# Reordering a block of a sparse-expert pipeline: the next block's first choice of keys moved between two vector stages, one output stage moved ahead of a spread, weight one-hots written in halves

## The chip, the cores and the metric

The kernel runs on one core of one Trainium2 chip. The metric is the device time of one execution in microseconds (us), lower is better. The core has five engines with queues of their own: TensorE (PE in the profile; PEld is its weight load), VectorE (DVE), ScalarE (ACT), GpSimd (POOL) and SyncE (SP, which issues the transfers). Each engine runs its own program in order; semaphores tie them together.

## The reference, cut to what matters

64 images become 2304 tokens of 256 features. A first layer embeds patches, a recurrent gate and an MLP follow (the first third of the time, not touched here). The last layer is a product-key mixture of single experts, and all that is changed lies in it:

```python
sim = einsum('pbnhd,hkpd->pbnhk', q, keys)          # 8 heads, 2 x 64 keys
sx, ix = top_k(sim[0], 8); sy, iy = top_k(sim[1], 8)
scores, pk = top_k(sx[..., :, None] + sy[..., None, :], 8)   # 8 of 64 pairs
indices = take_along_axis(ix * 64 + iy, pk)         # 64 of 4096 experts per token
h = gelu_new(einsum('bnd,bnhkd->bnhk', x, down_embed[indices]))
h = softmax(scores) * h
out = einsum('bnhk,bnhkd->bnd', h, up_embed[indices])
```

## The kernel before, in words

The kernel never gathers expert rows. An expert's number is split into 128 x 32 places. For every token TensorE computes the activation of all 4096 experts densely (`down`), VectorE builds one-hot rows of the 64 chosen experts (`hots`), TensorE multiplies the one-hots into a 128 x 32 weight map per token (`spread`), VectorE multiplies activations and weight maps (`products`), and TensorE multiplies the result with all 4096 output rows (`up`).

The 18 tiles of 128 tokens are worked in NBLK = 9 blocks i = 0..8 of two tiles r = 0, 1; tile T = 2i + r. There is no scheduler: each engine's order is written out by hand. In a middle block the orders are, with the line of the definition in brackets:

- **VectorE** (`full_block` L1378): `products(i,0)` [L1320], eight products in chunks; `hots(2i+1)` [L1296]; `final(i-1,1)` [L1332], which adds an output tile to the residual; `products(i,1)`; then `choices(i)` [L1350] for the next block: `top_keys(2i+2)` [L1222], `top_pairs` [L1241], `final(i,0)`, `experts` [L1270], `top_keys(2i+3)`, `weights(2i+2)` [L1283], `top_pairs`, `experts`, `hots(2i+2)`, `weights(2i+3)`.
- **TensorE** (`full_block` L994): `spread(i,0)` [L925] in four units, each followed by a piece of `up(i-1,1)` [L941], with `turn_picks(i,1)` [L916] after the second; the rest of `up(i-1,1)`; `spread(i,1)` in four units with the pieces of the first eighth of `down(i+1)` [L830] between them; `up(i,0)` in two halves, each followed by a half of `sim(i+1,1)` [L901] (the scores against the keys); `down` pieces q = 1..7; `turn_picks(i+1,0)`; `down` pieces q = 8..15; `sim(i+2,0)`.
- **ScalarE** (`full_block` L691): `product_parts` [L650] casts each of VectorE's products to half precision; `copy_turned` [L614] and `copy_sims` [L628] bring transposed picks and scores out of bank 6; `gelus` [L643] takes the 16 `down` pieces out of two banks in turn; `split_features` [L637] follows the first gelu.
- **GpSimd** (`block_rests` L540): `product_rests(i,0)` and `product_rests(i,1)` [L531], the remainder of each cast; then `exps_step(2i+2)` [L514], whose power at L521 is the softmax's exponential; `split_features`; `exps_step(2i+3)`.
- **SyncE** [L403, L417] stores an output tile after its `final`, then loads the next residual and, once per block, the features two blocks ahead.

Four waits are used below; the change edits that of `spread` alone. `up(i,r)` begins with `pe.wait_ge(s_of, 2 * i + r + 2)` [L945]; `s_of` starts at 2 [L891] and each `final` adds one, so the stage of tile T waits until the `final` of tile T-1 is done. `down_piece(i,q)` begins with `pe.wait_ge(s_a, 16 * i + q + 1)` [L833]; `s_a` starts at 2 [L848] and each gelu adds one, so piece q waits for the gelu of piece q-2. `spread` waits for the one-hots (`s_oh`) [L928], and `turn_picks` for `weights` (`s_pk`). The four chunks that `products` may be ahead of GpSimd form a ring (`RING = 4`).

Of the kernel before, what the change touches and what calls it, by code (L numbers as in the profile page):

```python
# [85 lines left out]
TOPK_LINKS, HOT_LINKS = 13, 2  # L86
# [3 lines left out]
def vit_tower_kernel(nc, t):  # L90
    ctx = ExitStack()
    with ctx:
# [347 lines left out]
        def _(pool):  # L440
# [117 lines left out]
        def _(act):  # L558
# [122 lines left out]
            product_parts(0, 0, 0, 0, 4)  # L681
            copy_turned(1)
            product_parts(0, 0, 0, 4, 8)
            copy_sims(2, True)
            product_parts(0, 0, 1, 0, 8)
            copy_sims(3, True)
            split_features(feat_parts[0], 0, 32)
            copy_turned(2)
            copy_sims(4, True)

            def full_block(i, par, loads):  # L691
# [7 lines left out]
                if loads is not None:  # L699
                    split_features(feat_parts[par], par, loads)  # L700
                gelus(i + 1, other, 1, GATE)
                copy_turned(2 * i + 2)
                gelus(i + 1, other, GATE, BQ)
                if i + 2 < NBLK:
                    copy_sims(2 * i + 4, True)

            for i in range(1, NBLK - 2, 2):
                for n in range(2):
                    full_block(i + n, 1 - n, i * 8 + (24 if n == 0 else 40))
            full_block(NBLK - 2, 1, None)  # L710
            last = NBLK - 1
            product_parts(last, 0, 0, 0, 4)
            copy_turned(TILES - 1)
            product_parts(last, 0, 0, 4, 8)
            product_parts(last, 0, 1, 0, 8)
# [3 lines left out]
        def _(pe):  # L719
# [181 lines left out]
            def sim(i, par, r, n):  # L901

                turns = 2 * i - 1 if i > 1 and r == 0 else 2 * i
# [64 lines left out]

            spread(0, 0, 0)
            spread(0, 0, 1)  # L970
            turn_picks(0, 1, 4)
            spread(0, 0, 2)
            spread(0, 0, 3)
            for n in range(2):
                sim(1, 1, 0, n)
            for u in range(4):
                spread(0, 1, u)
            pe.wait_ge(s_up, 16)
            up(0, 0, 0, 0, EB)
            for n in range(2):  # L980
                sim(1, 1, 1, n)
            turn_picks(1, 0, 8)
            for n in range(2):
                sim(2, 0, 0, n)

            def first_spread(i, other, sim_halves):

                for u in range(4):
                    spread(i, 0, u)
                    up(i - 1, other, 1, u, u + 1)  # L990
                    if u == 1:
                        turn_picks(i, 1, sim_halves)

            def full_block(i, par):  # L994

                other = 1 - par
                first_spread(i, other, 4 * i + 6)
                up(i - 1, other, 1, 4, EB)
                for u in range(4):
                    spread(i, 1, u)  # L1000
                    down_piece(i + 1, feat_parts[other], 0, 3 * u, 3 * u + 3)
                up(i, par, 0, 0, 16)
                sim(i + 1, other, 1, 0)
                up(i, par, 0, 16, EB)
                sim(i + 1, other, 1, 1)
                down(i + 1, feat_parts[other], 1, GATE)
                turn_picks(i + 1, 0, 4 * i + 8)
                down(i + 1, feat_parts[other], GATE, BQ)
                if i + 2 < NBLK:
                    for n in range(2):  # L1010
                        sim(i + 2, par, 0, n)

            for i in range(1, NBLK - 2, 2):
                for n in range(2):
                    full_block(i + n, 1 - n)
            full_block(NBLK - 2, 1)
            last = NBLK - 1
            first_spread(last, 1, 4 * last + 4)
            up(last - 1, 1, 1, 4, EB)
            for u in range(4):  # L1020
                spread(last, 1, u)
            up(last, 0, 0, 0, EB)
            up(last, 0, 1, 0, EB)
# [3 lines left out]
        def _(dve):  # L1027
# [192 lines left out]
            per_tile = TOPK_LINKS + HOT_LINKS  # L1220
# [75 lines left out]
            def hots(T, lk):  # L1296
# [20 lines left out]
                lk(V.tensor_tensor(b_hi, b_lo, of_pick(wt_hi, EB), ALU.mult))  # L1317
                V.tensor_tensor(b_lo, b_lo, of_pick(wt_lo[:, :, :], EB), ALU.mult).then_inc(s_oh, 1)  # L1318
# [31 lines left out]
            def choices(i, lk):  # L1350

                top_keys(2 * i + 2, lk)
                top_pairs(0, lk)
                final(i, 0)
                experts(0, lk)
                top_keys(2 * i + 3, lk)
# [99 lines left out]
```

## Time and profile before

| what | value |
|---|---|
| median of 3 runs | 943.34 us (942.82 to 945.49) |
| profiled execution, its own time | 946.83 us |
| its span, first to last instruction | 945.0 us |
| mean granted TensorE clock | 0.939 of full speed |
| busy shares | TensorE 88%, VectorE 76%, GpSimd 50%, ScalarE 35% |
| first product of block 0 to the span's end | 368.8 to 945.0 us |

The profile is of one execution. A timeline line gives the start in us from the span's start, the duration, the engine, the line of the kernel, the operation with its operands and shapes, and in brackets how long the engine had been idle before it and what released it. Neighbouring equal instructions are merged (x4 is four of them). PEclk is the TensorE clock that was granted, as a share of full speed: 1.0 is 2.4 GHz, 0.5 is 1.2 GHz.

### The profile page before, as it was taken

The numbers are of one execution on the slowest core, as the hardware profiler recorded it, in microseconds if no ns is written. First come the engines' busy times: TensorE is split into PE (matmuls) and PEld (weight loads), VectorE is DVE, ScalarE is ACT, GpSimd is POOL, SyncE is SP. The second block draws the span as 40 slices with busy tenths as digits, with TensorE's granted clock in tenths as the row PEclk, the third lists the DMA queues.
The fourth block names the chain that finished last, engine by engine and source line by source line (L and its number), as shares of the span: only waits on it lengthen the run. The fifth ranks groups of instructions, "written<-read, shape, count | busy, mean of one in ns | idle before, by whom it ended". The sixth has DMA issues, their size and how long they took to land.

```text
span 945.0 us, 23194 instructions
## 1 busy us (share of the span) xinstructions
PE 834.1 (88%) x9504; PEld 652.7 (69%) x9504; DVE 714.4 (76%) x2361; ACT 330.1 (35%) x549; POOL 472.8 (50%) x247
## 2 busy tenths in 40 slices
PE   7989999989999795757897997997997988979878
PEld 5757788657788473525686776876875866867767
DVE  1766754686734567898897888988988988979980
ACT  0342320442222254213353444353353443534530
POOL 0122221042211037777676757757766866767571
PEclk9999999999999796678899998998998998999979
DMA  9900119200010400000000100000000000000000
GB/s 351 389 1 1 50 62 366 111 0 17 33 51 1 190 12 2 1 11 3 24 13 2 31 7 24 14 2 24 12 2 25 13 2 24 12 5 22 2 14 12
DMA packets 14258, 45.85 MB, mean 49 GB/s; under 512 B 1872, under 2 KB 10704, under 8 KB 12624
## 3 DMA queue, kind: packets, MB, share of 16 engines
q1 hardware_dynamic: 13152, 44.05, 12.3%
q8 instruction: 71, 1.16, 0.5%
q10 hardware_dynamic: 1008, 0.42, 0.2%
q14 instruction: 27, 0.22, 0.1%
HBM read 33.19 MB, written 11.27 MB: 47 GB/s over the span
## 4 chain that ended last, share of the span: by engine, by line
PE 58%; DVE 23%; issue 9%; POOL 7%; ACT 2%; DVEq 0%; POOLq 0%; ACTq 0%
PE ps L837 17%; PE ps L785 10%; PE ps L948 9%; PE ps L803 7%; DVE arena L1316 7%; POOL arena L536 6%; PE ps L911 5%; PE ps L935 3%; DVE arena L1315 2%; DVE arena L1317 2%; PE ps L764 2%; DVE arena L1318 2%; PE ps L866 1%; DVE top_i L1235 1%; DVE arena L1327 1%
## 5 line engine op out<-in xcount | busy, mean ns | idle before, releaser
L536 POOL TENSOR_TENSOR arena<-arena 128x512 f16<-128x512 f32 x144 | 230.1, 1646 | 112.3 <-ACT arena L655 112.3
L948 PE MATMUL ps<-arena 128*128 128x256 f16 x1728 | 201.7, 276 | 1.5 <-issue 0.8
L837 PE MATMUL ps<-arena 128*128 128x256 f16 x1728 | 202.1, 277 | 0.1
L948 PEld LDWEIGHTS ps<-arena 128*128 128x128 f16 x1728 | 168.2, 99 | 27.6 <-issue 6.1
L837 PEld LDWEIGHTS ps<-arena 128*128 128x128 f16 x1728 | 168.1, 99 | 26.6 <-issue 6.0
L521 POOL TENSOR_TENSOR exps<-row_exp,exps_in 128x56 f32<-128x56 f32 x18 | 166.9, 9274 | 1.4
L655 ACT ACTIVATE arena<-arena 128x512 f16<-128x512 f32 x144 | 105.3, 782 | 158.4 <-DVE arena L1327 157.7
L1327 DVE SCALAR_TENSOR_TENSOR arena<-arena,prod_scale,ps 128x512 f32<-128x512 f32 x144 | 103.3, 746 | 53.5 <-POOL arena L536 22.4
L646 ACT ACTIVATE arena<-ps,act_scale 128x512 f32<-128x512 f32 x144 | 99.0, 688 | 91.4 <-PE ps L837 91.0
L935 PE MATMUL ps<-arena 64*128 64x32 f16 x4608 | 72.7, 179 | 58.6 <-DVE arena L1318 53.4
L935 PEld LDWEIGHTS ps<-arena 64*128 64x128 f16 x4608 | 65.0, 97 | 82.8 <-DVE arena L1318 58.3
L785 PE MATMUL ps<-arena 128*128 128x384 f32 x336 | 111.4, 487 | 4.4 <-ACT arena L589 4.4
L464 POOL TENSOR_TENSOR rstd<-var_eps,neg_half 128x3 f32<-128x3 f32 x24 | 20.5, 855 | 185.2 <-DVE var_eps L1063 185.2
L785 PEld LDWEIGHTS ps<-arena 128*128 128x128 f32 x336 | 62.6, 190 | 47.1 <-ACT arena L589 6.8
L1316 DVE TENSOR_TENSOR arena<-iota_row,turned 128x8192 f16<-128x8192 f16 x18 | 88.3, 4906 | 0.6
L911 PE MATMUL ps<-w_sim,feat 128*128 128x512 f32 x144 | 76.2, 656 | 0.0
L634 ACT ACTIVATE arena<-ps 128x512 f32<-128x512 f32 x36 | 21.5, 597 | 133.4 <-PE ps L911 133.4
L803 PE MATMUL ps<-arena 128*128 128x256 f32 x288 | 63.7, 381 | 1.5 <-ACT arena L612 1.1
L803 PEld LDWEIGHTS ps<-arena 128*128 128x128 f32 x288 | 54.2, 190 | 9.9 <-ACT arena L612 1.5
L518 POOL TENSOR_TENSOR exps_in<-score 128x56 f32<-128x56 f32 x18 | 5.0, 280 | 106.7 <-DVE spare L1033 106.7
L1235 DVE FIND_INDEX8 top_i<-top_v,arena 128x8 uint16<-128x64 f32 x288 | 56.3, 216 | 0.0
L764 PE MATMUL ps<-arena 128*128 128x256 f32 x216 | 50.1, 395 | 4.3 <-DMA arena<-in_patches 4.3
(137 smaller groups left out, 909.2 us busy)
## 6 DMA issues: line engine op xcount, KB each, us to landing
arena<-in_patches SPq DMA_DIRECT2D x4, 1152.0 KB, 13.3
arena<-in_up SPq DMA_DIRECT2D x1, 4096.0 KB, 27.3
up_parts_dram<-arena SPq DMA_DIRECT2D x1, 4096.0 KB, 12.0
arena<-in_down SPq DMA_DIRECT2D x1, 4096.0 KB, 12.9
arena<-up_parts_dram SPq DMA_DIRECT2D x1, 4096.0 KB, 12.3
arena<-in_patches SPq DMA_DIRECT2D x6, 384.0 KB, 15.1
resid_dram<-arena SPq DMA_DIRECT2D x6, 384.0 KB, 2.3
feat_dram<-arena SPq DMA_DIRECT2D x6, 384.0 KB, 2.8
```

The costliest lines, as they stand in the source:

```text
L521: pool.tensor_tensor(exps[:, :].rearrange("p (h k) -> p h k", h=HEADS)[:, :, 1:TOPK], row_exp[:, 0:HEADS * (TOPK - 1)].rearrange("p (h k) ...
L536: pool.tensor_tensor(act_parts[:, par, :, at:at + 16, 1], ring[:, ch % RING, :].rearrange("p (b t) -> p b t", t=16), act_parts[:, par, :, ...
L646: nc.scalar.activation(acts[:, par, 2 * q:2 * q + 2, :], ps[:, q % 2, :].rearrange("p (b n) -> p b n", b=2), ACT.Gelu_apprx_tanh, scale=ac ...
L655: nc.scalar.activation(act_parts[:, par, :, at:at + 16, 0], ring[:, ch % RING, :].rearrange("p (b t) -> p b t", t=16), ACT.Copy).then_inc( ...
L785: ins = nc.tensor.matmul(out_slot(OUT_USE[kind, k] + n), w, cols[:, n_c % 2, c, :], start=(c == 0), stop=(c == DC - 1))
L803: ins = nc.tensor.matmul(row_slot(j), hidden[:, n, j * P:(j + 1) * P], w_mlp2[:, n, :], start=(n == 0), stop=(n == HC - 1))
L837: ins = nc.tensor.matmul(ps[:, q % 2, b * GT:(b + 1) * GT], down_parts[:, 2 * q + b, w, c * EA:(c + 1) * EA], parts[:, x, c * GT:(c + 1) * ...
L911: ins = nc.tensor.matmul(ps[:, 6, :], feat2[:, par, c, r * P:(r + 1) * P], w_sim[:, c, n * 512:(n + 1) * 512], start=False, stop=(c == DC ...
L935: ins = nc.tensor.matmul(ps[:, 2 + u % 2 * 2 + m, p * EB:(p + 1) * EB], hot_a[p0:p0 + PAIRS, tt, :], part[p0:p0 + PAIRS, tt, :], start=(n ...
L948: ins = nc.tensor.matmul(ps[:, 7, r * DIM:(r + 1) * DIM], act_parts[:, par, b, r * P:(r + 1) * P, x], up_parts[:, b, w, :], start=(b == 0 ...
L1316: V.tensor_tensor(pairwise(hot_a), places_row(EA), of_pick(at_a, EA), ALU.is_equal)
L1327: V.scalar_tensor_tensor(out=ring[:, ch % RING, :].rearrange("p (b t) -> p b t", t=16), in0=acts[:, par, :, at:at + 16], scalar=prod_scale ...
```

## The change

Each engine's separate first, middle and last blocks become one function `block_of_two(i, par)`, called for i = 0..8 with conditions for the ends. In the middle blocks the order changes as follows.

- VectorE: `top_keys(2i+2)`, `top_pairs` and `experts` for the next block's first tile move up to stand between `products(i,0)` and `hots(2i+1)`. `final(i-1,1)` moves from behind `hots(2i+1)` to ahead of it, behind that choice; `final(i,0)` moves behind the second choice.
- TensorE: `sim(i+1,1)` moves into the rest of `up(i-1,1)`; `up(i,0)` moves ahead of `spread(i,1)`; `down` pieces q = 1..7 now directly follow `spread(i,1)`.
- ScalarE: `copy_sims(2i+3)` moves ahead of the second `product_parts`.
- GpSimd: `exps_step(2i+2)` moves between the two `product_rests`.
- `hots` writes its two weight one-hots in halves, with one signal for each half, and `spread` waits for one half at a time.

In block 0 `sim(1,0)` moves ahead of the first spread. In block 8 `final(7,1)` stands ahead of `hots(17)`, and the first pieces of `up(8,0)` lie between the units of `spread(8,1)`. The core of the diff:

```diff
             def block_rests(i, par):
                 product_rests(i, par, 0)
+                exps_step(2 * i + 2)
                 product_rests(i, par, 1)
-                exps_step(2 * i + 2)
...
+            def block_of_two(i, par):
                 other = 1 - par
                 product_parts(i, par, 0, 0, 4)
                 copy_turned(2 * i + 1)
                 product_parts(i, par, 0, 4, 8)
+                if i + 1 < NBLK:
+                    copy_sims(2 * i + 3, True)
                 product_parts(i, par, 1, 0, 8)
-                gelus(i + 1, other, 0, 1)
-                copy_sims(2 * i + 3, True)
+                if i and i + 1 < NBLK:
+                    gelus(i + 1, other, 0, 1)
+                if i + 2 < NBLK:
+                    split_features(feat_parts[par], par, 16 * (i // 2 + 2))
...
-                turns = 2 * i - 1 if i > 1 and r == 0 else 2 * i
+                turns = 2 * i - 1 + r if i else 0
...
-                if u == 0:
-                    pe.wait_ge(s_oh, 2 * i + r + 1)
+                if u % 2 == 0:
+                    pe.wait_ge(s_oh, 2 * (2 * i + r) + u // 2 + 1)
...
+            sim(1, 1, 0, 0)
+            sim(1, 1, 0, 1)
+
+            def block_of_two(i, par):
+                other = 1 - par
+                more = i + 1 < NBLK
                 for u in range(4):
                     spread(i, 0, u)
+                    if i:
+                        up(i - 1, other, 1, u, u + 1)
                     if u == 1:
-                        turn_picks(i, 1, sim_halves)
+                        turn_picks(i, 1, 4 * i + (6 if more else 4))
+                if i:
+                    up(i - 1, other, 1, 4, 16)
+                if more:
+                    sim(i + 1, other, 1, 0)
+                if i:
+                    up(i - 1, other, 1, 16, EB)
+                if more:
+                    sim(i + 1, other, 1, 1)
+                if i == 0:
+                    pe.wait_ge(s_up, 16)
+                if more:
+                    up(i, par, 0, 0, EB)
                 for u in range(4):
                     spread(i, 1, u)
+                    if not more:
+                        up(i, par, 0, u, u + 1)
+                    elif i:
+                        down_piece(i + 1, feat_parts[other], 0, 3 * u, 3 * u + 3)
+                if not more:
+                    up(i, par, 0, 4, EB)
+                    up(i, par, 1, 0, EB)
+                if more:
+                    if i:
+                        down(i + 1, feat_parts[other], 1, GATE)
+                    turn_picks(i + 1, 0, 4 * i + 8)
+                    if i:
+                        down(i + 1, feat_parts[other], GATE, BQ)
                 if i + 2 < NBLK:
+                    sim(i + 2, par, 0, 0)
+                    sim(i + 2, par, 0, 1)
...
-                lk(V.tensor_tensor(b_hi, b_lo, of_pick(wt_hi, EB), ALU.mult))
-                V.tensor_tensor(b_lo, b_lo, of_pick(wt_lo[:, :, :], EB), ALU.mult).then_inc(s_oh, 1)
+                wt_2, wt_2lo = of_pick(wt_hi, EB), of_pick(wt_lo[:, :, :], EB)
+                for p0 in range(0, PAIRS, PAIRS // 2):
+                    half = slice(p0, p0 + PAIRS // 2)
+                    lk(V.tensor_tensor(b_hi[:, half], b_lo[:, half], wt_2[:, half], ALU.mult))
+                    V.tensor_tensor(b_lo[:, half], b_lo[:, half], wt_2lo[:, half], ALU.mult).then_inc(s_oh, 1)
...
+            def block_of_two(i, par):
+                T = 2 * i
+                more = i + 1 < NBLK
+                products(i, par, 0)
+                if more:
+                    top_keys(T + 2, lk)
+                    top_pairs(0, lk)
+                    experts(0, lk)
+                if i:
+                    final(i - 1, 1)
+                hots(T + 1, lk)
+                products(i, par, 1)
+                if more:
+                    top_keys(T + 3, lk)
+                    weights(T + 2, 0, lk)
+                    top_pairs(1, lk)
+                    experts(1, lk)
+                final(i, 0)
+                if more:
+                    hots(T + 2, lk)
+                    weights(T + 3, 1, lk)
```

## Rows read from the trace of the kernel before

**Rows 1.** The page, part 1: busy time, share of the span, instructions.

```profile
PE 834.1 (88%) x9504; PEld 652.7 (69%) x9504; DVE 714.4 (76%) x2361; ACT 330.1 (35%) x549; POOL 472.8 (50%) x247
```

**Rows 2.** Timeline of VectorE, block 3: start, duration, line, [idle before, releaser].

```profile
566.13 2.72 DVE L1327 SCALAR_TENSOR_TENSOR arena<-arena,prod_scale,ps 128x512 f32<-128x512 f32 x4 [2.25 <-issue]
...
573.59 0.60 DVE L1301 TENSOR_TENSOR wt_lo<-arena,turned 128x128 f16<-128x128 f32 x1
...
593.92 0.22 DVE L1228 MAX8 top_v<-arena 128x8 f32<-128x64 f32 x1
...
600.75 1.10 DVE L1246 MAX8 score<-arena 128x8 f32<-128x64 f32 x8
...
604.71 0.69 DVE L1263 TENSOR_TENSOR arena<-arena,top_f 128x1024 f16<-128x1024 f16 x1
...
607.58 0.22 DVE L1228 MAX8 top_v<-arena 128x8 f32<-128x64 f32 x1
...
620.93 0.28 DVE L1301 TENSOR_TENSOR wt_lo<-arena,turned 128x128 f16<-128x128 f32 x1
...
629.12 0.21 DVE L1287 TENSOR_REDUCE norm_z<-exps 128x8 f32<-128x64 f32 x1
...
632.08 2.06 DVE L1327 SCALAR_TENSOR_TENSOR arena<-arena,prod_scale,ps 128x512 f32<-128x512 f32 x3 [2.11 <-issue]
```

**Rows 3.** Timeline of TensorE in the same block.

```profile
565.06 0.97 PE L935 MATMUL ps<-arena 64*128 64x32 f16 x64
...
570.60 9.67 PE L948 MATMUL ps<-arena 128*128 128x256 f16 x87
585.36 1.03 PE L935 MATMUL ps<-arena 64*128 64x32 f16 x64 [5.08 <-DVE arena L1318]
...
591.79 5.40 PE L948 MATMUL ps<-arena 128*128 128x256 f16 x48
...
606.14 9.33 PE L837 MATMUL ps<-arena 128*128 128x256 f16 x84
...
615.63 10.64 PE L837 MATMUL ps<-arena 128*128 128x256 f16 x96
626.11 0.38 PE L908 MATMUL ps<-arena 128*128 128x512 bf16 x1
...
631.01 0.96 PE L935 MATMUL ps<-arena 64*128 64x32 f16 x64
```

**Rows 4.** Timeline of ScalarE in the same block.

```profile
594.83 0.69 ACT L646 ACTIVATE arena<-ps,act_scale 128x512 f32<-128x512 f32 x1
...
606.83 0.62 ACT L640 ACTIVATE arena<-feat 128x512 f16<-128x512 f32 x1
```

**Rows 5.** Timeline of GpSimd in the same block.

```profile
567.77 15.19 POOL L536 TENSOR_TENSOR arena<-arena 128x512 f16<-128x512 f32 x8 [8.41 <-ACT arena L655]
...
616.18 9.28 POOL L521 TENSOR_TENSOR exps<-row_exp,exps_in 128x56 f32<-128x56 f32 x1
```

**Rows 6.** Timeline of VectorE: first products of blocks 0, 1 and 8.

```profile
368.83 2.72 DVE L1327 SCALAR_TENSOR_TENSOR arena<-arena,prod_scale,ps 128x512 f32<-128x512 f32 x4
...
433.50 1.41 DVE L1327 SCALAR_TENSOR_TENSOR arena<-arena,prod_scale,ps 128x512 f32<-128x512 f32 x2 [0.43 <-issue]
...
894.08 2.72 DVE L1327 SCALAR_TENSOR_TENSOR arena<-arena,prod_scale,ps 128x512 f32<-128x512 f32 x4 [0.36 <-issue]
```

**Rows 7.** Timeline of TensorE in the last block.

```profile
893.02 0.96 PE L935 MATMUL ps<-arena 64*128 64x32 f16 x64 [3.27 <-DVE arena L1318]
...
913.31 1.89 PE L935 MATMUL ps<-arena 64*128 64x32 f16 x128 [3.66 <-DVE arena L1318]
...
918.82 12.16 PE L948 MATMUL ps<-arena 128*128 128x256 f16 x96
```

**Rows 8.** Stretches after two gaps: from:to, length, busy by engine, PEclk, DMA.

```profile
894.60:898.10 3.50, 3.50 (x130) 2.90 (x123) 2.45 (x5) 3.21 (x7) 2.38 (x2) 0.51 0.00 0
...
911.70:921.90 10.20, 6.97 (x271) 5.87 (x272) 7.52 (x11) 4.96 (x7) 5.84 (x5) 0.50 0.10 29
```

More of the change, by code:

```diff
@@ L85 @@
 LOOP_CHAIN = 55
-TOPK_LINKS, HOT_LINKS = 13, 2
 assert OUT_USES % OB == 0
@@ L695, in full_block @@
                 product_parts(i, par, 0, 4, 8)
+                if i + 1 < NBLK:
+                    copy_sims(2 * i + 3, True)
                 product_parts(i, par, 1, 0, 8)
-                gelus(i + 1, other, 0, 1)
-                copy_sims(2 * i + 3, True)
[L699 to L703, printed above, removed]
+                if i and i + 1 < NBLK:
+                    gelus(i + 1, other, 0, 1)
+                if i + 2 < NBLK:
+                    split_features(feat_parts[par], par, 16 * (i // 2 + 2))
+                if i and i + 1 < NBLK:
+                    gelus(i + 1, other, 1, GATE)
+                if i + 1 < NBLK:
+                    copy_turned(2 * i + 2)
+                if i and i + 1 < NBLK:
+                    gelus(i + 1, other, GATE, BQ)
                 if i + 2 < NBLK:
                     copy_sims(2 * i + 4, True)
[L707 to L715, printed above, removed]
+            for i in range(NBLK):
+                block_of_two(i, i % 2)
         @block.tensor
@@ L967, in _ @@
             down(1, feat_parts[1], TURN_FIRST, BQ)
[L969 to L984, printed above, removed]
@@ L1007, in full_block @@
-                turn_picks(i + 1, 0, 4 * i + 8)
-                down(i + 1, feat_parts[other], GATE, BQ)
-                if i + 2 < NBLK:
[L1010 to L1023, printed above, removed]
+                    if not more:
[11 more added lines that the diff above has]
+                        down(i + 1, feat_parts[other], GATE, BQ)
@@ L1026, in _ @@
+                if i + 2 < NBLK:
+                    sim(i + 2, par, 0, 0)
+                    sim(i + 2, par, 0, 1)
+            for i in range(NBLK):
+                block_of_two(i, i % 2)
         @block.vector
@@ L1349, in _ @@
             lk, n = linker(start_chain)
-            def choices(i, lk):
-                top_keys(2 * i + 2, lk)
-                top_pairs(0, lk)
-                final(i, 0)
-                experts(0, lk)
-                top_keys(2 * i + 3, lk)
-                weights(2 * i + 2, 0, lk)
-                top_pairs(1, lk)
-                experts(1, lk)
-                hots(2 * i + 2, lk)
-                weights(2 * i + 3, 1, lk)
+            def block_of_two(i, par):
[15 more added lines that the diff above has]
+                    experts(1, lk)
+                final(i, 0)
+                if more:
+                    hots(T + 2, lk)
+                    weights(T + 3, 1, lk)
             top_keys(0, lk)
@@ L1371, in _ @@
             weights(1, 1, lk)
-            products(0, 0, 0)
-            hots(1, lk)
-            products(0, 0, 1)
-            choices(0, lk)
-            pre = start_chain + n[0]
-            def full_block(i, par, lk):
-                products(i, par, 0)
-                hots(2 * i + 1, lk)
-                final(i - 1, 1)
-                products(i, par, 1)
-                choices(i, lk)
-            for i in range(1, NBLK - 2, 2):
-                lk, n = linker((i - 1) * (2 * per_tile) + pre)
-                for m in range(2):
-                    full_block(i + m, 1 - m, lk)
-                assert n[0] == 4 * per_tile, (n[0], per_tile)
-            lk, n = linker(pre + (NBLK - 3) * 2 * per_tile)
-            full_block(NBLK - 2, 1, lk)
-            pre += (NBLK - 2) * 2 * per_tile
-            last = NBLK - 1
-            lk, n = linker(pre)
-            products(last, 0, 0)
-            hots(2 * last + 1, lk)
-            final(last - 1, 1)
-            products(last, 0, 1)
-            final(last, 0)
-            final(last, 1)
+            for i in range(NBLK):
+                block_of_two(i, i % 2)
+            final(NBLK - 1, 1)
 def kernel(x, L0_tok_W, L0_tok_b, L0_attn_g1, L0_attn_b1, L0_attn_Wa, L0_attn_ba, L0_attn_Wb, L0_attn_bb,
```

22 lines of the change are left out of this document (removed).

## The prediction

> **What bounds the kernel now.** I began with the page's busy shares [rows 1]: TensorE 88%, VectorE 76%. That is an average over stages, so the second view was the timeline of one middle block, engine by engine. Its period is 65.95 us (565.06 to 631.01 for TensorE, 566.13 to 632.08 for VectorE) [rows 2, 3]; the seven blocks 1 to 7 take 460.6 us together, from 433.50 to 894.08, 65.8 each [rows 6]. Inside it the two engines wait for each other in turn. TensorE stands 5.08 us at 580.3 for the one-hots of `hots(2i+1)`; VectorE stands 2.1 to 2.3 us at the block's start for the spread that TensorE reaches late [rows 2, 3]. The reader should see two details. The first `hots`, from 573.59 until TensorE goes on at 585.36, takes 11.8 us while GpSimd still works on its remainders (15.19 us for eight of them) [rows 2, 3, 5]; the second, 620.93 to 629.12, takes 8.19 beside GpSimd's power [rows 2, 5]. And behind the second spread TensorE has a whole `up` stage to do before it needs ScalarE's gelus again [rows 3, 4].
>
> **The change, step by step, in a middle block.** Zero is the first product of the block; TensorE begins its spread 1.07 earlier (565.06 against 566.13) [rows 2, 3].
>
> *VectorE, first half.* The products take 7.46 (to 573.59). The first choice moves in behind them: keys, pairs, experts and one `final` lasted 13.66 (593.92 to 607.58) [rows 2]. The new order has just these four things ahead of `hots`, so `final(i-1,1)` ends at 7.46 + 13.66 = 21.1. `hots` then runs beside the power, not beside the remainders: 8.19, and the halves add something. A product over 1024 elements, the size of a half, took 0.69 [rows 2]. Four of them replace two of twice the size: between nothing and one such piece, 0.7; I take 0.4. So `hots` is 8.6 and its first half is ready 1.4 (two pieces) before its end, at 21.1 + 7.2 = 28.3.
>
> *TensorE, first half.* Spread, four pieces of `up` and the transposes end at 4.47 (570.60) [rows 3]. 96 dense products take 10.48 (615.63 to 626.11), 0.109 each [rows 3]. Another 39 of `up(i-1,1)` end at 8.7; the two moved `sim` halves cost what 606.14 - 591.79 leaves over 96 products, 3.9; the last 48 take 5.2. TensorE stands before `up(i,0)` at 17.8. That stage needs the `final` of the tile before, and `final` now stands behind the choice, at 21.1. So a **new wait of 3.3 us** takes the place of the old 5.08; before, `final` came ahead of `products(i,1)`, long before it was needed. Everything on TensorE's queue stands behind it: `up(i,0)`, 10.5, ends at 31.6. Only then comes `spread(i,1)`, whose one-hots have been there since 28.3: the half signals and the quicker `hots` gain nothing here, and VectorE waits.
>
> *Second half, from the spread at S = 31.6.* First product at S + 1.1, last at S + 8.5. TensorE does its spread with the pieces of q = 0 in about 5.4 (565.06 to 570.60 held the same plus a transpose) and q = 1 in 1.3: S + 6.7. Piece q = 2 needs the gelu of q = 0, which on ScalarE is queued behind all eight `product_parts` of the second tile; in the trace this gelu starts 0.9 after the products end (594.83 against 593.92) and lasts 0.69 [rows 2, 4]. It ends at S + 10.1: a **second new wait, 3.4 us**. Before, `up(i,0)` lay here and covered it. `split_features` (0.62) [rows 4] behind that gelu just fits beside piece q = 2. Six pieces of twelve products, 7.9, end at S + 18.0. `turn_picks` needs `weights(2i+2)`: S + 8.5 + 6.8 (keys, 593.92 to 600.75) + 0.9 (the rest of 629.12 to 632.08 less 2.11 idle) [rows 2] = S + 16.2, no wait. Transposes 0.3, eight pieces 10.5, `sim(i+2,0)` 4.9 (626.11 to 631.01) [rows 3]: S + 33.7; first product of the next block S + 34.8. VectorE would be ready at S + 16.2 + 6.8 + 8.6 + 0.9 = S + 32.5, so TensorE sets the period: 31.6 + 34.8 = **66.4 at full clock**, against 65.95. Idle time says the same: 3.3 + 3.4 in place of 5.1.
>
> *Clock.* After the two shortest long gaps of the trace, 3.27 and 3.66 us [rows 7], the granted clock stood at 0.51 for 3.5 us and at 0.50 for 10.2 [rows 8], the lower level of 1.2 GHz. The old gap was followed by a spread, which a low clock lengthens little (1.03 for 64 against 0.97) [rows 3]. Both new gaps are followed by dense products. 96 of them begun 3.1 us before the end of a low stretch took 12.16, not 10.64 [rows 3, 7, 8]: half of the low time is lost. The cost per gap lies between nothing (the clock holds) and 2.7 (5.4 low microseconds behind it). Nearest is the gap of 3.27: 3.5 low, 1.7 lost if all of it is dense work. As part of a stretch can lie inside the gap and not every gap must bring one, I take 1.1: 66.4 + 2.2 = 68.6 per block.
>
> *Cover that is kept.* GpSimd's moved power (9.28) [rows 5] starts at about 15.8 (7.5 + 6.8 + 1.1 for the pairs' maxima [rows 2] and the small subtraction) and ends at 25, before the second remainders at 34. The moved `copy_sims` waits on ScalarE until 18 and the next `product_parts` is due at 33. On SyncE the feature load follows the store of `final(i-1,1)`, now at 21 where it was at 19, and is needed at 42. None costs anything; GpSimd's or ScalarE's moves would cost what they overrun those margins.
>
> **Sum.** Blocks 1 to 6: 6 x 68.6. Block 7 has no `sim` behind it, VectorE sets its end: 31.6 + 1.1 + 32.5 = 65.2. Together 476.8, or 16.2 more than 460.6. Block 0 has no `up` from before and no `down`; VectorE alone sets it: 7.5 + 13.2 + 8.6 + 7.5 + 6.8 + 0.9 + 6.8 + 8.6 + 0.9 = 60.8 (13.2 is 13.66 without its `final`) against 64.7 (368.83 to 433.50) [rows 6]: 3.9 less, the one place where the quicker `hots` and the half signal pay. Block 8: `final(7,1)` ahead of `hots(17)` holds VectorE until `up(7,1)` ends, 909.65 or 15.6 after the first product [rows 6, 7]; the first half of `hots` comes at 15.6 + 0.5 + 7.2 = 23.3 where the spread began at 19.2; less 1.3 for twelve interleaved products of `up(8,0)` and 1.3 for TensorE's earlier start there: 1.5 more. In all 16.2 - 3.9 + 1.5 = 13.8 more. The profiled execution takes 946.8 (span 945.0), 3.5 over the median of 943.3; the difference carries over: 960.6 there, **957 us** as a median.
>
> GpSimd's power and `hots` overlapped without loss, 8.19 [rows 2, 5]. The Trainium skill (SBUF — State Buffer, Who interferes with whom) says otherwise: a VectorE operation with two SBUF inputs and a GpSimd operation that reads SBUF exclude each other, and the later one waits until the first is through. By that rule `hots` would start 4 us later beside each power; in the middle blocks the wait for `up(i,0)` covers this, in block 0 it would come twice, and the sum would be 965. The row disagrees, and the sum stands.
>
> **Rivals.**
> 1. *The clock holds.* Then blocks 1 to 6 take 66.4, block 7 64.1: 462.5, 1.9 more; with the ends the total is 0.5 less, 943. For it: the new gaps are 1.7 shorter than the old. Against it: gaps of 3.27 and 3.66 were both followed by the low level [rows 7, 8].
> 2. *Faster: the wait for `final` does not bind.* Place: TensorE before `up(i,0)`. If the stage can start at 17.8, the spread starts at 28.3, together with its first half of one-hots; a middle block is 28.3 + 34.8 + 1.1 = 64.2, block 7 60.8, together 446 or 14.6 less; with the ends 17 less, 926. It decides from the point where `final` ends before 17.8. For it: the long idle of 5.08 does go. Against it: the rows for the choice leave `final` 3.3 late, and the wait's count asks for it.
> 3. *Slower still*: both gaps draw the full 2.7: 3.2 more per block, about 21 more, 978.
>
> **How the numbers follow.** A measurement of this kernel can tell about 0.3%, 2.8 us, from no change. The forecast with clock costs of 0.4 and up per gap, rival 3 included, has 0.80; rival 1 with what lies near it 0.12; rival 2 with other gains 0.08. Costs of 0.3 to 2.0 per gap span 946 to 968; the range reaches a little further down, towards rival 1: 945 to 969. So slower 0.80, same 0.12, faster 0.08.
>
> **What would show it.** In the profile after: TensorE idle about 3.3 before each `up(i,0)`, released by VectorE's `final`, and about 3.4 within `down` at its third piece, released by ScalarE's gelu; no long wait of `spread(i,1)` for `hots`; `hots(2i+1)` at 8.6; the granted clock at 0.5 after the gaps; VectorE idle about 4 ahead of `products(i,1)`. I am wrong if `up(i,0)` follows `sim` without a wait, if `down` runs through, or if periods fall under 65.

## The result and the profile after

The changed kernel takes 957.94 us (median of 4 runs, 953.46 to 958.72) against 944.41 before (4 runs); a fifth execution on record took 957.40. That is a ratio of 1.0134, 95% interval 1.0101 to 1.0166: 1.3% slower. The forecast was 957.0 in a range of 945 to 969, slower; it came out so. The execution that was profiled is the fastest of those of the changed kernel, 953.46 with a span of 951.6, so its rows show less of the difference than the medians do: 6.6 us of span (951.6 less 945.0) where the medians differ by 13.5.

The starts of each block's first product, read from the timelines, give the periods:

| | block 0 | 1 | 2 | 3 | 4 | 5 | 6 | 7 | 8, to the end |
|---|---|---|---|---|---|---|---|---|---|
| before | 64.7 | 66.5 | 66.1 | 66.0 | 65.6 | 66.2 | 66.0 | 64.2 | 50.9 |
| changed | 60.1 | 66.5 | 68.0 | 68.1 | 68.1 | 68.1 | 68.1 | 66.2 | 52.4 |

So block 0 gives 4.6, the seven blocks behind it cost 12.5 and the last one 1.4. Block 0 begins 2.8 earlier in this execution (366.07 against 368.83 [rows 6]). Ahead of it only `sim(1,0)` and the halves of `hots(0)` are new, and in the runs below, most of which have the changed program there, that point lies anywhere between 365.6 and 369.4: it says nothing of the change.

The page's first part, whole span:

```profile
PE 835.9 (88%) x9504; PEld 652.3 (69%) x9504; DVE 691.2 (73%) x2397; ACT 327.1 (34%) x549; POOL 429.1 (45%) x247
```

TensorE's busy time is nearly what it was [rows 1]. VectorE's fell from 714.4 to 691.2. No engine has clearly more work and the time is longer, so one looks for waits first. VectorE in block 4 of the changed kernel, as in [rows 2]:

```profile
628.72 2.72 DVE L1309 SCALAR_TENSOR_TENSOR arena<-arena,prod_scale,ps 128x512 f32<-128x512 f32 x4 [2.43 <-issue]
...
649.38 0.48 DVE L1318 SCALAR_TENSOR_TENSOR arena<-ps,out_scale,arena 128x256 f32<-128x256 f32 x1
649.78 0.28 DVE L1280 TENSOR_TENSOR wt_lo<-arena,turned 128x128 f16<-128x128 f32 x1
...
656.29 0.69 DVE L1300 TENSOR_TENSOR arena<-arena,wt_lo 128x1024 f16<-128x1024 f16 x1
...
663.30 2.73 DVE L1309 SCALAR_TENSOR_TENSOR arena<-arena,prod_scale,ps 128x512 f32<-128x512 f32 x4 [5.00 <-PE ps L924]
...
693.56 0.21 DVE L1266 TENSOR_REDUCE norm_z<-exps 128x8 f32<-128x64 f32 x1
...
696.84 2.72 DVE L1309 SCALAR_TENSOR_TENSOR arena<-arena,prod_scale,ps 128x512 f32<-128x512 f32 x4 [2.43 <-issue]
```

Zero is 628.72. `final(3,1)` (L1318) ends at 21.1, and `hots` follows at once. It takes 8.5, from 649.78 to 658.3, where the first `hots` of a block took 11.7 beside GpSimd's remainders, from 573.59 until it released TensorE at 585.3 [rows 2, 3, 5]; the first half is out at 28.3 (656.29 + 0.69). But the product that waits for its spread begins at 34.6: VectorE stands 5.00, released by TensorE. TensorE in the same block, as in [rows 3]:

```profile
633.71 0.24 PE L924 MATMUL ps<-arena 64*128 64x32 f16 x6 [0.84 <-issue]
...
645.54 1.88 PE L900 MATMUL ps<-w_sim,feat 128*128 128x512 f32 x4
650.01 12.31 PE L937 MATMUL ps<-arena 128*128 128x256 f16 x96 [2.58 <-DVE arena L1318]
662.25 0.96 PE L924 MATMUL ps<-arena 64*128 64x32 f16 x64
...
667.69 1.81 PE L826 MATMUL ps<-arena 128*128 128x256 f16 x15
672.20 8.04 PE L826 MATMUL ps<-arena 128*128 128x256 f16 x72 [2.70 <-ACT arena L645]
...
680.39 10.64 PE L826 MATMUL ps<-arena 128*128 128x256 f16 x96
690.87 0.38 PE L897 MATMUL ps<-arena 128*128 128x512 bf16 x1
...
695.77 0.96 PE L924 MATMUL ps<-arena 64*128 64x32 f16 x64
```

Two gaps stand where one of 5.08 stood: 2.58 ahead of `up(4,0)`, released by VectorE's L1318, the `final`; and 2.70 within `down` behind 15 products, released by ScalarE's L645, the gelu. The second spread, at 662.25, no longer waits for one-hots; it follows `up` directly. ScalarE around the second gap, as in [rows 4]:

```profile
670.84 0.77 ACT L654 ACTIVATE arena<-arena 128x512 f16<-128x512 f32 x1 [0.47 <-DVE arena L1309]
671.48 0.66 ACT L645 ACTIVATE arena<-ps,act_scale 128x512 f32<-128x512 f32 x1
```

The gelu (L645) comes straight behind the last cast (L654). GpSimd's remainders and its power, as in [rows 5]:

```profile
630.36 10.41 POOL L535 TENSOR_TENSOR arena<-arena 128x512 f16<-128x512 f32 x8 [9.23 <-ACT arena L654]
...
644.63 9.27 POOL L520 TENSOR_TENSOR exps<-row_exp,exps_in 128x56 f32<-128x56 f32 x1
```

The eight remainders take 10.41, not 15.19, and the power, 644.63 to 653.9, now lies beside `hots`. Last, the clock behind the two gaps, as in [rows 8]:

```profile
650.30:653.60 3.30, 3.30 (x18) 2.32 (x17) 3.27 (x2) 0.00 (x0) 3.30 (x1) 0.50 0.30 88
...
672.20:680.00 7.80, 7.80 (x72) 7.00 (x73) 7.62 (x60) 4.47 (x7) 4.56 (x6) 1.00 0.01 3
```

Behind the first gap TensorE works at 0.50 for the 3.3 us shown: its 96 products take 12.31 where the 96 at 680.39 take 10.64 at full clock. Behind the second, of nearly the same length, the clock holds.

How the loss of a middle block splits, waits and clock, is read from whole blocks: block 3 before, block 4 of the changed kernel. A line has the stretch, its length, the busy time of PE, PEld, DVE, ACT and POOL (with counts), PEclk and DMA. The first line is the low stretch around the old gap.

```profile
584.00:590.90 6.90, 5.54 (x229) 4.02 (x231) 5.36 (x9) 3.13 (x5) 2.77 (x3) 0.51 0.29 81
566.13:632.08 65.95, 59.94 (x924) 48.41 (x923) 58.47 (x211) 27.79 (x45) 45.85 (x21) 0.95 0.05 14
628.72:696.84 68.12, 60.83 (x924) 48.77 (x923) 55.98 (x214) 27.31 (x45) 41.02 (x21) 0.97 0.05 13
```

The block is 2.2 longer. TensorE idles 7.3 in place of 6.0, and the same 924 products keep it busy 60.83 in place of 59.94: 1.3 is waiting, 0.9 is clock. The mean granted clock is higher than before all the same (0.97 against 0.95). The old low stretch was longer, but it lay in the gap and under the spread; the new one lies on dense products.

### The profile page after: what moved, and what is told of

Read it like the earlier page. It is cut to its first block, busy times and chain, and to the rows that moved or that the text cites. A ratio compares the mean times of both kernels' runs of the same rounds, so it can differ in the third digit from the quotient of the medians.

```text
span 951.6 us, 23248 instructions
## 1 busy us (share of the span) xinstructions
PE 835.9 (88%) x9504; PEld 652.3 (69%) x9504; DVE 691.2 (73%) x2397; ACT 327.1 (34%) x549; POOL 429.1 (45%) x247
## 3 DMA queue, kind: packets, MB, share of 16 engines
q1 hardware_dynamic: 13152, 44.05, 12.1%
## 4 chain that ended last, share of the span: by engine, by line
PE 57%; DVE 21%; POOL 10%; issue 8%; ACT 4%; DVEq 0%; POOLq 0%; ACTq 0%
PE ps L826 17%; PE ps L937 12%; PE ps L774 10%; POOL arena L535 8%; PE ps L792 7%; DVE top_i L1214 3%; DVE arena L1309 3%; PE ps L900 2%; DVE top_v L1207 2%; ACT arena L654 2%; DVE arena L1295 2%; PE ps L753 2%; DVE pick L1229 2%; PE ps L924 1%; PE ps L855 1%
## 5 line engine op out<-in xcount | busy, mean ns | idle before, releaser
L535 POOL TENSOR_TENSOR arena<-arena 128x512 f16<-128x512 f32 x144 | 186.5, 1339 | 166.7 <-ACT arena L654 166.7
L937 PE MATMUL ps<-arena 128*128 128x256 f16 x1728 | 209.0, 282 | 24.0 <-DVE arena L1318 22.0
L826 PE MATMUL ps<-arena 128*128 128x256 f16 x1728 | 199.7, 275 | 18.7 <-ACT arena L645 18.5
L937 PEld LDWEIGHTS ps<-arena 128*128 128x128 f16 x1728 | 171.0, 101 | 59.4 <-issue 34.8
L654 ACT ACTIVATE arena<-arena 128x512 f16<-128x512 f32 x144 | 104.2, 780 | 188.2 <-DVE arena L1309 187.8
L645 ACT ACTIVATE arena<-ps,act_scale 128x512 f32<-128x512 f32 x144 | 98.6, 686 | 91.7 <-PE ps L826 91.4
L774 PEld LDWEIGHTS ps<-arena 128*128 128x128 f32 x336 | 62.6, 190 | 47.1 <-ACT arena L588 6.8
L1295 DVE TENSOR_TENSOR arena<-iota_row,turned 128x8192 f16<-128x8192 f16 x18 | 79.6, 4425 | 0.6
L900 PE MATMUL ps<-w_sim,feat 128*128 128x512 f32 x144 | 74.2, 641 | 0.0
## 6 DMA issues: line engine op xcount, KB each, us to landing
arena<-in_patches SPq DMA_DIRECT2D x4, 1152.0 KB, 13.5
arena<-up_parts_dram SPq DMA_DIRECT2D x1, 4096.0 KB, 12.1
```

Of the source, the lines that this page charges most:

```text
L535: pool.tensor_tensor(act_parts[:, par, :, at:at + 16, 1], ring[:, ch % RING, :].rearrange("p (b t) -> p b t", t=16), act_parts[:, par, :, ...
L645: nc.scalar.activation(acts[:, par, 2 * q:2 * q + 2, :], ps[:, q % 2, :].rearrange("p (b n) -> p b n", b=2), ACT.Gelu_apprx_tanh, scale=ac ...
L654: nc.scalar.activation(act_parts[:, par, :, at:at + 16, 0], ring[:, ch % RING, :].rearrange("p (b t) -> p b t", t=16), ACT.Copy).then_inc( ...
L774: ins = nc.tensor.matmul(out_slot(OUT_USE[kind, k] + n), w, cols[:, n_c % 2, c, :], start=(c == 0), stop=(c == DC - 1))
L826: ins = nc.tensor.matmul(ps[:, q % 2, b * GT:(b + 1) * GT], down_parts[:, 2 * q + b, w, c * EA:(c + 1) * EA], parts[:, x, c * GT:(c + 1) * ...
L900: ins = nc.tensor.matmul(ps[:, 6, :], feat2[:, par, c, r * P:(r + 1) * P], w_sim[:, c, n * 512:(n + 1) * 512], start=False, stop=(c == DC ...
```

## The experiments

The theory is that the loss is two new waits of TensorE, for `final` and for the gelu, with the low clock on top. Its rivals are the clock alone; the halved one-hots or VectorE's queue; slack that VectorE would fill anyway; or the move of `up` as such. The moves of `exps_step`, `copy_sims` and `final(i,0)` were not undone one by one; all three stay in the versions below that beat the kernel before. All times are medians beside runs of the kernel before on the same chip, which took 944.2 to 945.8. The changed kernel was not run again beside them, so differences from its 957.9 are between chips; the kernel before took 944.4 beside it. Periods are from one profile each.

### The final early, alone

```diff
                 for h in range(HEADS):
                     ins = V.max_index(pick[:, h, :], score[:, h, :], pair_sums[:, h, :])
                 lk(ins)
+                if between is not None:
+                    between()
...
-                    top_pairs(0, lk)
+                    top_pairs(0, lk, (lambda: final(i - 1, 1)) if i else None)
                     experts(0, lk)
-                if i:
+                elif i:
                     final(i - 1, 1)
```

> The changed kernel with final(i-1,1) moved into the first choice, right behind the eight pick indices, some 3.5 us earlier than now; nothing else. Theory (the wait of up(i,0) for that final is one of two new waits): TensorE starts up(i,0) without a long wait, the gap of 2.6 to 3.2 us ahead of it is gone together with the low clock behind it, the spread of the second tile starts about 4.5 us earlier in the block, and the period of a middle block falls from 68.1 to about 63.5 (65 if the wait for the gelu now draws the low clock): 920 to 930 in all. Rival 1 (the clock alone is the loss, the wait stands where VectorE would set the end anyway): the gap shrinks but the period stays above 66.5, 950 or more. Rival 2 (the halved one-hots and the longer VectorE queue are the loss): no change, 955 to 959.

Measured: 931.5 (929.1 to 932.2), ratio 0.985 [0.982, 0.987]; middle periods 64.7 to 65.7. TensorE in block 3 of that kernel, whose first product is at 555.45:

```profile
571.75 1.88 PE L900 MATMUL ps<-w_sim,feat 128*128 128x512 f32 x4
573.47 10.64 PE L937 MATMUL ps<-arena 128*128 128x256 f16 x96
584.05 0.96 PE L924 MATMUL ps<-arena 64*128 64x32 f16 x64
...
593.99 9.70 PE L826 MATMUL ps<-arena 128*128 128x256 f16 x72 [2.85 <-ACT arena L645]
...
603.85 10.64 PE L826 MATMUL ps<-arena 128*128 128x256 f16 x96
```

The 96 products of `up(3,0)` follow the `sim` without a gap and take 10.64; the second spread begins 28.6 after the block's start, not 33.5. One `final` that stands 3.6 us earlier (17.1 after the block's start, not 20.7) is worth 26 us. Rival 1 asked for periods above 66.5 and rival 2 for no change; both fall. The gelu's wait stays (2.85), and now it draws the low clock: 72 products take 9.70 where they took 8.04. Without these 1.7 the period of 64.9 would lie near the 63.5 of the theory; the theory had given this case, 65, but the total of 931.5 lies just above the 920 to 930 written for it.

### The gelus early, alone

```diff
-                product_parts(i, par, 1, 0, 8)
+                product_parts(i, par, 1, 0, 6)
                 if i and i + 1 < NBLK:
                     gelus(i + 1, other, 0, 1)
+                product_parts(i, par, 1, 6, 8)
+                if i and i + 1 < NBLK:
+                    gelus(i + 1, other, 1, 2)
                 if i + 2 < NBLK:
                     split_features(feat_parts[par], par, 16 * (i // 2 + 2))
                 if i and i + 1 < NBLK:
-                    gelus(i + 1, other, 1, GATE)
+                    gelus(i + 1, other, 2, GATE)
```

> The changed kernel with the first gelu of the next block ahead of the last two product_parts of the second tile on ScalarE, and the second gelu ahead of split_features; nothing else. Theory (piece q = 2 of down waits for a gelu queued behind eight product_parts): the gap of 2.6 to 3.2 us within down falls under 1, the period of a middle block falls by about 2 to 2.5, from 68.1 to 65.6 to 66.1, 940 to 946 in all. Rival 1 (VectorE sets the block's end, so TensorE's wait is slack): the gap goes, the period stays at 68. Rival 2 (ScalarE's gelu now holds the last casts and with them GpSimd and the products): the products of the second tile take 1 us longer and half of the gain is lost, 948 to 952.

Measured: 945.8 (936.9 to 947.8, 10 runs), ratio 0.9995 [0.997, 1.002] to the kernel before: 12 us under the changed kernel and within the 940 to 946 that was expected; both rivals fall. Periods of blocks 1 to 6 spread from 65.15 to 68.1. The ten runs spread widely too, and their mean granted clock goes with the time: 0.963 in the fastest, 0.953 to 0.955 in those above 947. TensorE in two of its blocks, and the clock behind the gap ahead of `up`:

```profile
581.98 10.64 PE L940 MATMUL ps<-arena 128*128 128x256 f16 x96 [2.84 <-DVE arena L1321]
...
602.53 6.72 PE L829 MATMUL ps<-arena 128*128 128x256 f16 x60 [1.00 <-ACT arena L645]
...
647.16 12.31 PE L940 MATMUL ps<-arena 128*128 128x256 f16 x96 [2.64 <-DVE arena L1321]
```

```profile
582.00:585.40 3.40, 3.40 (x32) 3.05 (x33) 3.37 (x3) 0.00 (x0) 3.40 (x1) 1.00 0.26 79
648.30:651.70 3.40, 3.40 (x19) 2.34 (x17) 3.37 (x2) 0.00 (x0) 2.76 (x1) 0.50 0.33 94
```

The wait within `down` is down to 1.00 at its fourth piece (602.53), and the total fell with it, so it was no slack. And one kernel shows the clock's price by itself: a gap of 2.84 in block 3 leaves the clock at 1.00 and the 96 products take 10.64, one of 2.64 in block 4 brings 0.50 and they take 12.31. The periods of these two blocks, 65.17 and 66.81, differ by the same 1.6. The length of the gap alone does not decide: the longer one was harmless.

### Both

The two edits above in one kernel.

> Both edits together: the early final and the early gelus. Theory (two separate waits that add): the second spread starts near 28.5 to 29 of the block and down runs nearly through, so that VectorE's own work sets the period: 61 to 62.5 per middle block, 905 to 915 in all, under both kernels. Rival 1 (the two waits hide each other, only one can be won): not below the better of the two single edits by more than 3 us.

Measured: 915.4 (913.1 to 916.1), ratio 0.968 [0.965, 0.970], 42.5 under the changed kernel, 29 under the kernel before. The edits alone had given 26.5 and 12.1; together they give more than the sum, and the low clock that the early final alone had moved to the second gap is gone: block 4 runs at 1.00. Rival 1 falls. Middle periods are 61.7 to 62.6, so the total is a fraction above the 905 to 915 that was written. TensorE and VectorE in block 4 of that kernel:

```profile
633.21 10.64 PE L940 MATMUL ps<-arena 128*128 128x256 f16 x96
643.78 0.96 PE L927 MATMUL ps<-arena 64*128 64x32 f16 x64
...
653.74 6.72 PE L829 MATMUL ps<-arena 128*128 128x256 f16 x60 [0.97 <-ACT arena L645]
...
660.63 10.64 PE L829 MATMUL ps<-arena 128*128 128x256 f16 x96
```

```profile
614.78 2.72 DVE L1314 SCALAR_TENSOR_TENSOR arena<-arena,prod_scale,ps 128x512 f32<-128x512 f32 x4 [1.12 <-issue]
...
644.84 2.72 DVE L1314 SCALAR_TENSOR_TENSOR arena<-arena,prod_scale,ps 128x512 f32<-128x512 f32 x4 [0.43 <-PE ps L927]
...
677.07 2.72 DVE L1314 SCALAR_TENSOR_TENSOR arena<-arena,prod_scale,ps 128x512 f32<-128x512 f32 x4 [1.13 <-issue]
```

VectorE's waits ahead of its two sets of products are 1.12 and 0.43; around these TensorE's one long gap is 0.97. The block as a whole:

```profile
614.78:677.07 62.29, 59.02 (x921) 47.88 (x923) 55.99 (x214) 27.09 (x45) 41.04 (x21) 1.00 0.05 15
```

Against block 4 of the changed kernel TensorE idles 3.3 in place of 7.3 and is busy 59.0 in place of 60.8. The order of the large stages is good; one `final` and two gelus stood too late in it.

### The one-hots whole again

In the changed kernel the two weight one-hots are written whole, with one signal, as before the change.

```diff
-                for p0 in range(0, PAIRS, PAIRS // 2):
-                    half = slice(p0, p0 + PAIRS // 2)
-                    lk(V.tensor_tensor(b_hi[:, half], b_lo[:, half], wt_2[:, half], ALU.mult))
-                    V.tensor_tensor(b_lo[:, half], b_lo[:, half], wt_2lo[:, half], ALU.mult).then_inc(s_oh, 1)
+                lk(V.tensor_tensor(b_hi, b_lo, wt_2, ALU.mult))
+                V.tensor_tensor(b_lo, b_lo, wt_2lo, ALU.mult).then_inc(s_oh, 1)
...
-                if u % 2 == 0:
-                    pe.wait_ge(s_oh, 2 * (2 * i + r) + u // 2 + 1)
+                if u == 0:
+                    pe.wait_ge(s_oh, 2 * i + r + 1)
```

> The changed kernel with the two weight one-hots written whole again and one signal. Theory (the second spread waits for up(i,0), not for the one-hots): middle blocks unchanged within 0.3, block 0 about 1 longer, 1 to 3 us more in all (959 to 961). Rival (the halves cost VectorE instructions that matter): 2 to 4 us less.

Measured: 959.6 (958.8 to 959.8): block 0 is 61.3 in place of 60.1, block 1 is 66.5 as it was, and blocks 3 to 6 are unchanged at 68.0 to 68.2; block 2 took 69.5. The total is as expected, but 1.7 is less than two runs of one kernel can differ by; the rival's 2 to 4 us less did not come. So the halves hurt nothing, and block 0, where VectorE sets the pace, is the one place where they are seen to help.

The same edit on the kernel with both edits, where it should set the pace everywhere:

> The kernel with the early final and the early gelus, but with the weight one-hots written whole and one signal, as before the change. Theory (once the wait for final is gone the second spread waits for the one-hots, so the halves pay in every block, some 1.0 to 1.4 at the second spread less 0.4 of extra instructions, twice where VectorE sets the whole period): about 0.6 to 1.2 more per block, 5 to 10 us more than with the halves, 920 to 926. Rival (the halves are worth nothing anywhere): within 2 us of the kernel with both edits, 913 to 917.

Measured: 920.8 (920.1 to 923.1), 5.4 more than with the halves; periods 62.7 to 63.0 against 61.7 to 62.6. So the halves are worth some 0.7 per block once the waits are gone.

### Up behind the second spread again

```diff
-                if more:
-                    up(i, par, 0, 0, EB)
                 for u in range(4):
                     spread(i, 1, u)
...
+                if more:
+                    up(i, par, 0, 0, EB)
```

> The changed kernel with one part undone: up(i,0) stands behind the second spread again, as before the change, and so covers the gelus. Theory (with the choice ahead of the one-hots TensorE has nothing to do between 17.8 and 28.4 of the block unless up(i,0) fills it): a gap of about 10 us before the second spread, low clock around it, no gap within down; the period is 28.4 + 6.4 + 10.5 + 9.2 + 0.3 + 10.5 + 4.9 + 1.1 = about 71.3, some 3 more per block than 68.1, 975 to 985 in all. Rival (moving up(i,0) ahead is the mistake of the change): 950 or less.

Measured: 975.5 (972.7 to 976.3), middle periods 70.7 to 71.3. The one long gap of each block, TensorE:

```profile
599.56 1.04 PE L924 MATMUL ps<-arena 64*128 64x32 f16 x64 [9.97 <-DVE arena L1300]
```

So the move of `up` is right for the new order of VectorE: without it TensorE idles 10 us in each block, and the longest period is as worked out, 71.3. That rival falls.

### The last block's final behind its one-hots

On the kernel with both edits, in the last block alone `final(7,1)` follows `hots(17)`.

```diff
-                elif i:
-                    final(i - 1, 1)
                 hots(T + 1, lk)
+                if i and not more:
+                    final(i - 1, 1)
```

> The kernel with the early final and the early gelus, and in the last block alone final(7,1) behind hots(17) again, as before the change. Theory (there final holds VectorE for up(7,1), 7.7 us of TensorE idle): the last spread begins 4 earlier, the last block takes 48 to 50 in place of 52.4, 911 to 913 in all. Rival (hots beside GpSimd's remainders loses what the earlier start wins): within 1 us of 915.4.

Measured: 908.6 (908.1 to 912.1), ratio 0.962 [0.960, 0.964]; the last block takes 48.95 in place of 52.4, within the 48 to 50 that was expected. Its gap ahead of the last spread:

```profile
879.45 1.00 PE L927 MATMUL ps<-arena 64*128 64x32 f16 x64 [2.86 <-DVE arena L1305]
```

It was 7.70 in the kernel with both edits. The total lies below the 911 to 913 that was written: the block explains 3.5 of the 6.8 between the medians, 915.4 and 908.6, and the rest stays open (the two were run on different chips, and the profiled execution here took 912.1). This is the fastest version of the study, 36 us under the kernel before.

### The gaps filled with work of no use

In the changed kernel, blocks 1 to 7, TensorE multiplies 24 pairs of table blocks ahead of `up(i,0)`, into a bank that the spread overwrites; nothing reads the sums, and every wait stays.

```diff
+                if i and more:
+                    pe.wait_ge(s_gf, 16 * i + 12)
+                    for b in range(24):
+                        nc.tensor.matmul(ps[:, 2, 0:DIM], up_parts[:, b, 0, 0:P], up_parts[:, b, 1, :],
+                                         start=True, stop=True)
                 if more:
                     up(i, par, 0, 0, EB)
```

> The changed kernel with 24 dense products of no use (2.6 us) on TensorE in the gap ahead of each up(i,0) of blocks 1 to 7, into a bank that the spread overwrites later; the waits stay as they are. Theory (the wait costs its own length and the low clock behind it, two things): the clock stays at full speed there, 96 products take 10.6 in place of 12.3, the period falls from 68.1 to about 66.4, 943 to 949 in all. Rival (the clock costs nothing, the wait alone does): no change, 955 to 960.

Measured: 950.9 (949.9 to 955.2), ratio 1.0074 [1.0045, 1.0104]. TensorE in block 3, and the second gap of block 5:

```profile
582.85 2.78 PE L984 MATMUL ps<-arena 128*128 128x256 f16 x24
586.33 10.64 PE L937 MATMUL ps<-arena 128*128 128x256 f16 x96 [0.70 <-DVE arena L1323]
...
606.84 8.03 PE L826 MATMUL ps<-arena 128*128 128x256 f16 x72 [2.24 <-ACT arena L645]
```

```profile
741.30 9.70 PE L826 MATMUL ps<-arena 128*128 128x256 f16 x72 [2.67 <-ACT arena L645]
```

`up` still waits for `final`, but behind a gap of 0.70 its products take 10.64, and in blocks 2 to 7 the second spread comes 1.6 to 1.7 earlier. Period 3 falls from 68.1 to 66.45, period 7 from 66.2 to 63.9; block 1, which had drawn no low clock there, stays at 66.4. Blocks 4 to 6 stay at 68.0 to 68.2 all the same, and block 2 takes 69.3: there the second gap, in blocks 2 to 6 harmless until now, is followed by the low clock (in block 5, 72 products in 9.70 where block 3 has 8.03). This is where the total misses the 943 to 949. The rival, 955 to 960, falls.

To settle that, the second gap was filled too:

```diff
                     if i:
-                        down(i + 1, feat_parts[other], 1, GATE)
+                        down(i + 1, feat_parts[other], 1, 2)
+                        pe.wait_ge(s_sims, 4 * i + 8)
+                        for b in range(22):
+                            nc.tensor.matmul(ps[:, 6, 0:DIM], up_parts[:, b, 0, 0:P], up_parts[:, b, 1, :],
+                                             start=True, stop=True)
+                        down(i + 1, feat_parts[other], 2, GATE)
```

> The changed kernel with both gaps of blocks 1 to 7 filled with products of no use: 24 ahead of up(i,0) as in the run before, and 22 (2.4 us) into bank 6 ahead of down's piece q = 2; the waits stay. Theory (in the run before, blocks 4 to 6 kept 68.1 because the low clock came behind the second gap instead): no low clock in blocks 2 to 7, every middle period 66.3 to 66.6, the figure forecast for full clock; 943 to 948 in all. Rival (the second gap's products come at a cost of their own, or the 68.1 of blocks 4 to 6 had another cause): periods stay at 68, 950 or more.

Measured: 944.6 (942.5 to 947.2, 10 runs), ratio to the kernel before 0.999 [0.998, 1.001]; periods 2 to 6 are 66.45 to 66.6. Block 1 alone misses the figure, with 68.6 and one low stretch within `down`. TensorE in block 3:

```profile
581.51 2.78 PE L984 MATMUL ps<-arena 128*128 128x256 f16 x24
585.28 10.64 PE L937 MATMUL ps<-arena 128*128 128x256 f16 x96 [0.99 <-DVE arena L1328]
...
602.93 2.56 PE L1002 MATMUL ps<-arena 128*128 128x256 f16 x22
605.82 8.03 PE L826 MATMUL ps<-arena 128*128 128x256 f16 x72 [0.32 <-ACT arena L645]
```

The two waits remain (24 + 22 useless products and 0.99 + 0.32 idle stand in their place), the clock holds, and the period is within 0.2 of the 66.4 that was forecast for full clock. The change loses 13 us, and 46 products of no use per block win them back. So with the clock held, what the waits cost and what the change gains elsewhere cancel against the kernel before, whose own gap still draws the low clock.

Not tried: letting `up(i,0)` start without the `final`. Both tiles of a block sum in halves of one PSUM bank (`ps[:, 7]`), and without the wait VectorE would read one half while TensorE writes the other. What that would do no run shows; the other seven banks are in use.

## Why the prediction was right

Its steps against block 4 of the changed kernel, whose first product is at 628.72:

| step | forecast | measured |
|---|---|---|
| `final(i-1,1)` ends | 21.1 | 21.1 |
| TensorE ready for `up(i,0)` | 17.8 | 18.7 |
| wait there | 3.3 | 2.6 |
| `hots` takes; first half out | 8.6; 28.3 | 8.5; 28.3 |
| low clock behind that gap | 1.1 | 1.7 |
| second spread | 32.7 | 33.5 |
| third `down` piece, from the spread | 10.1 | 9.95 |
| wait there | 3.4 | 2.7 |
| low clock behind that gap | 1.1 | 0 |
| next first product, from the spread | 34.8 without clock | 34.6 |
| period | 68.6 | 68.1 |
| block 0 | 60.8 | 60.1 |
| block 7 | 65.2 | 66.2 |
| block 8 against before | +1.5 | +1.4 |

- *The two waits* were there, with the releasers named, and the two single edits showed them to be separate causes. In block 4 both were 0.7 shorter than forecast. TensorE reached them later, by 0.84 of idle time in the first spread (633.71) and 0.38 in the second for which the profile shows no releaser, while the starts that follow came within 0.2 of the forecast. In block 3, with 0.24 of such idle time, the waits were 3.20 and 3.18.
- *The clock*: its sum was near, its split was not. The forecast took 1.1 behind each gap as a mean, 2.2 in a middle block; measured were 1.7, and that is the 0.5 by which the period is off. In the profiled execution the first gap drew it in every block from 2 on, for 1.7, and the second in one block only. The runs with filled gaps show that the low clock can move from one gap to the other. In *block 7* `up(7,0)` began 0.2 later than forecast and took 12.2 in place of 11.6, and the rest behind the second spread took 32.6 in place of 32.5; that is the 1.0 by which it is off. The bound of 2.7 rests on 5.4 low microseconds that no row of the prediction shows; the trace before has 5.5 behind the old gap (585.36 to 590.9, first line of the whole blocks above).
- *One reading of the prediction does not hold.* "Idle time says the same" sets 3.3 + 3.4 against 5.1, which is 1.6 more, while 66.4 against 65.95 is 0.45 more. The two agree only if the old block paid some 1.1 for its low clock, which the prediction had put at little, from the 64 products of the spread alone (1.03 against 0.97). What it paid can be read off: TensorE is busy 59.94 there and 59.02 in block 4 of the kernel with both edits, at full clock, so some 0.9 went to the clock. The sum of 66.4 does not use that reading.
- *Blocks 1 to 7* cost 12.5 in the profiles, 16.2 in the forecast. That the medians agree to 1 us with 957 is partly luck. The profiled pair differs by 6.6 of span, not by 13.8: 2.8 of that lies ahead of block 0, 3.7 in blocks 1 to 7 and 0.7 in block 0. The four other executions of the changed kernel are 4 to 5 us slower, with a mean granted clock of 0.952 to 0.954 in place of 0.955. That points to more low clock in them, but they have no profile; the nearly equal kernel with the one-hots whole, profiled at a span of 956.9, has one block with low clock behind both gaps (block 2, 69.5).
- *Rival 1*, the clock holding, did not come true, but its sum did: with the clock held by products of no use, the kernel takes 944.6, where the rival's sum was 943. *Rival 2* failed as argued: `final` did bind, and moving it gave 931.5. The 926 named there was too low: middle blocks took 64.7 to 65.7, not 64.2, as the low clock behind the second gap costs 1.7 and not 1.1, and the last block took 53.95 in place of 52.4.
- *The rule of the Trainium skill* (SBUF — State Buffer, Who interferes with whom), by which `hots` and GpSimd's power exclude each other, is not borne out: they overlap from 649.8 to 653.9, the power takes 9.27 and `hots` 8.5, as `hots` does in block 8 (914.67 to 923.20), where GpSimd stands idle. Block 0, where the rule would cost twice 4 us, is even shorter than forecast.

## What to carry to other kernels

When a stage is moved, ask two things: whose wait did it cover in its old place, and which small instruction on another engine, queued behind something long, does somebody now wait for. Here the new order of the large stages is worth 29 us once the small instructions suit it. One addition to the residual, queued behind the choice, and two gelus, queued behind the last casts, turned that into a loss of 13. Work out for each move when every semaphore that the moved stage waits for is set in the new order, and move those setters first.

## What was not expected of the hardware

A gap of 2.64 us was followed by the lower clock level, one of 2.84 in the same kernel by the full one. In the changed kernel it was the first gap in each of blocks 2 to 7, with the final early or the first gap filled it was mostly the second. As the same instructions stand ahead of the 2.64 and the 2.84, the place in time is a likely cause; no run shows it by itself. Filling one gap handed the low clock to the other. Dense products of no use in the gaps, 46 per block, made the changed kernel 13 us faster (957.9 to 944.6) with every wait still in place.
